# A hybrid attention layer: q and k rows in the order (d, part), sums inverted once per batch, products of probs by values in one burst

**Profile.** The page is one execution under the profiler, slowest core; times in us unless marked ns, Lnnn a source line. Parts: engine busy times, 40 slices in busy tenths (PEclk is TensorE's granted clock), DMA queues, the critical chain, the costliest instruction groups (busy, mean ns, idle before and its releaser), DMA issues. The chain is left out here.

```text
span 2013.0 us, 31666 instructions
## 1 busy us (share of the span) xinstructions
PE 1493.7 (74%) x10596; PEld 1077.7 (54%) x10596; DVE 1091.9 (54%) x1899; ACT 781.1 (39%) x1279; POOL 265.7 (13%) x316
## 2 busy tenths in 40 slices
PE   6847766676667777667667644469998899978999
PEld 5734433343335544334334323357887777756887
DVE  6645544444428755344445438875656566645444
ACT  3204433443441224344344341125555344424554
POOL 3000100100102201010010013330000222211000
PEclk8867877777888858677777776769999899988999
DMA  8952222222225532222222223100000000000000
GB/s 291 354 215 93 90 87 95 91 83 92 90 75 184 197 107 100 87 89 80 92 91 82 89 82 105 62 21 0 1 0 0 4 1 0 0 1 11 22 21 32
DMA packets 65505, 161.97 MB, mean 80 GB/s; under 512 B 6432, under 2 KB 16288, under 8 KB 64160
## 3 DMA queue, kind: packets, MB, share of 16 engines
q1 hardware_dynamic: 55200, 127.58, 17.4%
q0 software_dynamic: 10240, 33.56, 5.1%
HBM read 93.49 MB, written 67.11 MB: 80 GB/s over the span
## 5 line engine op out<-in xcount | busy, mean ns | idle before, releaser
L677 DVE TENSOR_REDUCE attn_block_max<-bank 128x4 f32<-128x512 f32 x640 | 414.2, 683 | 366.8 <-PE bank L732 361.6
L651 ACT ACTIVATE attn_probs<-bank 128x512 f32<-128x512 f32 x640 | 355.2, 597 | 561.3 <-PE bank L732 558.4
L752 PE MATMUL bank<-q,k 49*128 49x512 f32 (+3 forms) x1024 | 343.1, 416 | 278.0 <-DMA q<-attn_shift_rows 187.8
L739 PE MATMUL bank<-k,q 48*128 48x512 f32 (+3 forms) x1024 | 367.5, 448 | 22.2 <-PEq L275 16.0
L1324 PE MATMUL bank<-xt_sb,ffn_w 128*128 128x512 f32 (+1 forms) x1536 | 372.4, 403 | 5.1 <-POOL ffn_w L1208 5.1
L752 PEld LDWEIGHTS bank<-q,k 49*128 49x128 f32 x1024 | 189.5, 219 | 343.7 <-DMA q<-attn_shift_rows 151.4
L1324 PEld LDWEIGHTS bank<-xt_sb,ffn_w 128*128 128x128 f32 x1536 | 292.2, 192 | 75.3 <-POOL ffn_w L1208 5.3
L1268 DVE TENSOR_TENSOR ffn_acc<-ffn_acc,ffn_relu 128x512 f32<-128x512 f32 x224 | 154.2, 691 | 178.7 <-ACT ffn_relu L1230 178.7
L1230 ACT ACTIVATE ffn_relu<-bank,ffn_bias_e,ffn_share 128x512 f32<-128x512 f32 x224 | 174.3, 778 | 151.3 <-PE bank L1324 151.3
L732 PE MATMUL bank<-later,pick 64*128 64x128 bf16 (+2 forms) x1280 | 224.4, 264 | 0.0
L732 PE MATMUL bank<-earlier,pick 64*128 64x128 bf16 (+2 forms) x1280 | 217.2, 258 | 0.0
(11 more groups left out here) (146 smaller groups left out, 1707.8 us busy)
## 6 DMA issues: line engine op xcount, KB each, us to landing
k<-k_parts SPq DMA_DIRECT2D x128, 192.0 KB
q<-q_parts SPq DMA_DIRECT2D x128, 192.0 KB
attn_v<-v_ones POOLq DMA_DIRECT2D x64, 256.0 KB, 7.2
weighed<-attn_raw POOLq DMA_DIRECT2D x64, 256.0 KB, 6.2
q_parts<-qkv_out_parts SPq DMA_DIRECT2D x16, 512.0 KB, 4.8
k_parts<-qkv_out_parts SPq DMA_DIRECT2D x16, 512.0 KB, 4.1
v_ones<-qkv_v SPq DMA_DIRECT2D x8, 1024.0 KB, 7.0
q_parts<-conv_out_parts SPq DMA_DIRECT2D x16, 512.0 KB, 3.2
```

The costliest lines, as they stand in the source:

```text
L651: act.activation(probs[r % 2][:, u, :], exp_bank[bank_of(u)][:, :], ACT.Exp, scale=SCALE).then_inc(s_exp_read, 1)
L677: dve.tensor_reduce(out, blocks, AX.X, ALU.max).then_inc(s_max_read, 1)
L739: pe.matmul(max_bank[bank_of(u)][:, c:c + w], q[r][at:at + ROWS, h, qt * P:(qt + 1) * P], k[r][at:at + ROWS, h, 0:w], start=(c == 0), stop ...
L752: pe.matmul(exp_bank[bank_of(u)][:, c:c + w], k[r][at:at + ROWS + 1, h, kt * P:(kt + 1) * P], q[r][at:at + ROWS + 1, h, kt * P:S], start=( ...
```

**Starting point.**

| | before |
|---|---|
| time, median of 3 runs | 2022.04 us |
| the profiled execution's time | 2014.66 us |
| its span in the trace | 2013.0 us |
| mean granted TensorE clock | 0.824 |
| TensorE busy | 1493.7 us, 74% |
| VectorE busy | 1091.9 us, 54% |
| ScalarE busy | 781.1 us, 39% |
| GpSimd busy | 265.7 us, 13% |
| transfers | 161.97 MB, mean 80 GB/s |

**Computes.**

```python
qkv = layernorm(x) @ Wqkv_w.T + Wqkv_b
ctx = causal_attn(q, k, v)              # softmax(q k^T / 4) v by head
conv_out = conv1d(ctx.T, conv_w, padding=1) + conv_b    # 3 taps
q2 = conv_out.T.reshape(b, s, 16, 16)
ctx2 = causal_attn(q2, k, v)            # the same k and v
x = x + (ctx2 @ out_w.T + out_b)
```

**Modification.** The rows of q and k in a buffer are ordered by channel and then by part, and no longer by part and then by channel; both have the same order, so the scores are the same sums. The products of probs by values of a group, which stood behind units 2, 5 and 8, all stand behind unit 5. The sums of a batch are loaded once as 128 x 64 elements, inverted within the attention's loop and stored; the next stage loads the inverses, repeated over 16 rows each, and GpSimd multiplies by them. The last batch's sums are inverted at the head of the next stage. The instruction stream's loops are cut to fit this (the batch numbers in `BY_BATCH`).

```diff
+        self.inverse = nc.dram_tensor("inverse", [B, P, H * S // P], F32, kind="Internal").ap()
...
-WEIGH_AT = {2: (0,), 5: (1, 3), 8: (2,)}
+RING = NG
+WEIGH_AT = {5: (0, 1, 3, 2)}
 TURN_AT = 3
+BY_BATCH = (RING + 2, 5)
...
+def sums_of(weighed, b):
+
+    return weighed[bass.ds(NG * b, NG), :, 1, 0].rearrange("g h (n t) -> (g h) n t", t=H * S // P)
...
             for i in range(TILES):
                 rows = src[:, first + i * ROWS_OUT:first + (i + 1) * ROWS_OUT, :]
                 sp.dma_start(dst[r][TILE * i:TILE * i + ROWS, :, :].rearrange("c h t -> c (h t)").bitcast(F32),
-                             rows.rearrange("s (d h) t -> s d (h t)", h=PER_TILE)).then_inc(self.s_loaded[r], 16)
+                             rows.rearrange("s (d h) t -> d s (h t)", h=PER_TILE)).then_inc(self.s_loaded[r], 16)
...
+        s_sums, s_inverse, s_inverse_out = sem("sums"), sem("inverse"), sem("inverse_out")
+        sums = sb("sums", [P, H * S // P])
...
+        def ends_batch(i, r, after):
+
+            return r == after and not (isinstance(i, int) and i < RING)
...
-                each_group(pool, step)
+                    if ends_batch(i, r, 1):
+                        for s in s_weighed:
+                            pool.wait_ge(s, 16 * 2 * turn)
+                        if not (isinstance(turn, int) and turn == 1):
+                            pool.wait_ge(s_inverse_out, 16 * (turn - 1))
+                        pool.dma_start(sums[:, :], sums_of(sh.weighed, turn - 1)).then_inc(s_sums, 16)
+                    if ends_batch(i, r, 3):
+                        pool.wait_ge(s_inverse, turn)
+                        pool.dma_start(sh.inverse[turn - 1], sums[:, :]).then_inc(s_inverse_out, 16)
+                each_group(pool, step, *BY_BATCH)
                 store_weighed(GROUPS - 1, GROUPS - 1)
-                for s, value in weighed:
+                for s, value in weighed + [(s_inverse_out, 16 * (B - 1))]:
                     pool.wait_ge(s, value)
...
                     if far:
-                        maxima(i + 2, r + 2, range(2, UNITS))
-                each_group(dve, step)
+                        maxima(i + 2, r + 2, range(2, UNITS // 2))
+                    if ends_batch(i, r, 2):
+                        wait_apart(dve, s_sums, 16 * turn)
+                        dve.reciprocal(sums[:, :], sums[:, :]).then_inc(s_inverse, 1)
+                    if far:
+                        maxima(i + 2, r + 2, range(UNITS // 2, UNITS))
+                each_group(dve, step, *BY_BATCH)
...
-        self.sums = [[sb(f"sums{p}{k}") for k in range(KT)] for p in range(2)]
+        self.sums = ctx.enter_context(nc.sbuf_tensor(f"{name}_sums", [P, H * S // P], F32))
+        self.inverse = [[sb(f"inverse{p}{k}") for k in range(KT)] for p in range(2)]
...
         for k in range(KT):
             groups = self.sh.weighed[bass.ds(NG * b + k * (NG // KT), NG // KT)]
-            for n, dst in enumerate((self.ratio[p][k], self.sums[p][k])):
-                sp.dma_start(dst[:, :], groups[:, :, n].rearrange("g h c t -> (g h) c t")).then_inc(self.s_in[p], 16)
-
-    def invert(self, dve, b, p, half):
-        dve.wait_ge(self.s_in[p], 16 * 2 * KT * (half + 1))
+            sp.dma_start(self.ratio[p][k][:, :], groups[:, :, 0].rearrange("g h c t -> (g h) c t")).then_inc(self.s_in[p], 16)
+            rows = self.sh.inverse[b].rearrange("(h n) t -> h (n t)", h=H)[k * (H // KT):(k + 1) * (H // KT), :]
+            sp.dma_start(self.inverse[p][k][:, :], rows.unsqueeze(1).broadcast_to([H // KT, HD, S])).then_inc(self.s_in[p], 16)
+
+    def load_last_sums(self, sp):
+        sp.dma_start(self.sums[:, :], sums_of(self.sh.weighed, B - 1)).then_inc(self.s_sums, 16)
+
+    def invert_last(self, dve):
+        dve.wait_ge(self.s_sums, 16)
+        dve.reciprocal(self.sums[:, :], self.sums[:, :]).then_inc(self.s_inverse, 1)
+
+    def store_last(self, sp):
+        sp.wait_ge(self.s_inverse, 1)
+        sp.dma_start(self.sh.inverse[B - 1], self.sums[:, :]).then_inc(self.s_stored, 16)
+        sp.wait_ge(self.s_stored, 16)
+
+    def multiply(self, pool, b, p, half):
+        pool.wait_ge(self.s_in[p], 16 * 2 * KT * (half + 1))
         for k in range(KT):
-            dve.reciprocal(self.sums[p][k][:, :], self.sums[p][k][:, :]).then_inc(self.s_recip, 1)
-
-    def multiply(self, pool, b, p):
-        for k in range(KT):
-            pool.wait_ge(self.s_recip, KT * b + k + 1)
             wait_apart(pool, self.s_ratio, KT * b + k)
-            pool.tensor_tensor(self.ratio[p][k][:, :], self.ratio[p][k][:, :], self.sums[p][k][:, :],
+            pool.tensor_tensor(self.ratio[p][k][:, :], self.ratio[p][k][:, :], self.inverse[p][k][:, :],
                                ALU.mult).then_inc(self.s_ratio, 1)
...
                 context.load(sp, 1, 1)
+                context.load_last_sums(sp)
+                context.store_last(sp)
...
-                        context.multiply(pool, b + 1, 1 - p)
+                        context.multiply(pool, b + 1, 1 - p, half + p)
...
-                context.invert(dve, 0, 0, 0)
                 for t in range(TAPS):
                     cut = slice(t * D, (t + 1) * D)
                     split_weights(None, dve, raw[:, :, cut], wp[0][:, :, cut], wp[1][:, :, cut],
                                   sh.s_later_w, 48, s_whi, s_wlo, t + 1)
                     if t == 0:
                         context.take_lo(dve, 0, 0)
-
-                def step(b, p, half, first, last):
-                    if not last:
-                        context.invert(dve, b + 1, 1 - p, half + p)
+                context.invert_last(dve)
+
+                def step(b, p, half, first, last):
                     out.low(dve, b, 0)
                     if not last:
...
                 context.load(sp, 1, 1)
+                context.load_last_sums(sp)
+                context.store_last(sp)
                 sp.wait_ge(s_wlo, 2)
...
                 split_weights(None, dve, raw, wp[0][:, :, :], wp[1][:, :, :], sh.s_later_w, 48, s_whi, s_wlo, 1)
                 context.take_lo(dve, 0, 0)
+                context.invert_last(dve)
                 split_weights(None, dve, gate_raw, sh.gate_w[0][:, :, :], sh.gate_w[1][:, :, :],
                               sh.s_later_w, 48, s_whi, s_wlo, 2)
 
                 def step(b, p, half, first, last):
-                    if not last:
-                        context.invert(dve, b + 1, 1 - p, half + p)
                     dve.wait_ge(s_biased, b + 1)
```

More of the change, by code:

```diff
@@ L454 @@
 EARLIER = ((1, slice(0, P), slice(0, P)), (0, slice(0, TILE), slice(TILE, P)))
-RING = NG
 def bank_of(u):
@@ L570, in attention, with each_group @@
         s_weighed = [sem(f"weighed{i}") for i in two]
+        s_sums, s_inverse, s_inverse_out = sem("sums"), sem("inverse"), sem("inverse_out")
         weighed = [(s, 16 * (GROUPS // 2)) for s in s_weighed]
-        def each_group(eng, step, head=2):
+        sums = sb("sums", [P, H * S // P])
+        def each_group(eng, step, head=2, turns=(GROUPS - RING) // RING):
             for i in range(head):
                 step(i, i % RING, i // RING)
-            with eng.Fori(0, (GROUPS - RING) // RING) as t:
+            with eng.Fori(0, turns) as t:
                 for n in range(head, head + RING):
                     step(RING * t + n, n % RING, t + n // RING)
-            for i in range(GROUPS - RING + head, GROUPS):
+            for i in range(RING * turns + head, GROUPS):
                 step(i, i % RING, i // RING)
+        def ends_batch(i, r, after):
+            return r == after and not (isinstance(i, int) and i < RING)
         def there(i, n):
@@ L825, in __init__ @@
         self.sh, self.weighed, self.hi, self.lo = sh, weighed, hi, lo
-        self.sums = [[sb(f"sums{p}{k}") for k in range(KT)] for p in range(2)]
+        self.sums = ctx.enter_context(nc.sbuf_tensor(f"{name}_sums", [P, H * S // P], F32))
+        self.inverse = [[sb(f"inverse{p}{k}") for k in range(KT)] for p in range(2)]
         self.ratio = [[sb(f"ratio{p}{k}") for k in range(KT)] for p in range(2)]
         self.s_in = [sem(f"in{p}") for p in range(2)]
-        self.s_recip, self.s_ratio, self.s_hi, self.s_lo = sem("recip"), sem("ratio"), sem("hi"), sem("lo")
+        self.s_ratio, self.s_hi, self.s_lo = sem("ratio"), sem("hi"), sem("lo")
+        self.s_sums, self.s_inverse, self.s_stored = sem("sums"), sem("inverse"), sem("stored")
     def wait_stores(self, sp):
@@ L905, in _ @@
                 pool.wait_ge(s_zero, 4 * KT)
-                context.multiply(pool, 0, 0)
+                context.multiply(pool, 0, 0, 0)
                 def step(b, p, half, first, last):
                     if not last:
-                        context.multiply(pool, b + 1, 1 - p)
+                        context.multiply(pool, b + 1, 1 - p, half + p)
                 each_batch(pool, step)
```

**Estimate beforehand.** The two attentions, waiting for q behind loads confined to three DMA engines, were taken to set the time. 325 us there plus 45 us for inversions made 370 us off 2022: 1655 us predicted, between 1580 and 1775.

**Outcome.** Faster: a run takes 18.9% less time than it did.

The kernel after takes 1640.14 us (median of 4 runs, 1633.79 to 1652.24); the kernel before took 2025.28 us beside it. The ratio is 0.811, with a 95% interval of 0.8055 to 0.8166. The profiled execution took 1633.79 us, its span is 1631.9 us and its mean granted clock 0.911.

The account below looks back on a forecast made before the run.

Parts of the forecast that it names:

- the gain of the row order: Two attentions: ordering loads (d, part) brings groups from 14.7 to 9.2 us, about 350 us less, 325 after the clock allowance.
- the burst's cost: Attention groups: a burst of sixteen products only moves work within a group, since ScalarE and VectorE hold banks; given nothing.
- three DMA engines: Loads of q and k: three parts outermost, so each load fills three engines and shift rows queue; sixteen with (d, part).
- the share of four: Attention in the kernel before: DMA engines only 0.25 busy, read as four of sixteen, moving 90 GB/s.
- 9.2 us for a group: Attention groups: near the quick group's 8.6 us, in place of 14.7; 5.5 us less in each of 64 groups.
- a clock that might not hold: Both attentions: some 25 us taken off the 350 us gain because the clock may not hold at 1.00.
- the late shift rows: Attention groups: shift rows may still be a little late, one reason for taking 9.2 us a group.
- The inversions: Convolution and output projection: smaller inversions in the attention replace them; 20 plus 35 us gained, minus 10, so 45 us.
- the last batch's way through memory: Inversions term: 10 us taken off its gain for the last batch's way through memory.
- its other side: Attentions stay as they are, burst makes ScalarE and VectorE wait 1.5 us in 64 groups: 2073 us; chance of slower 0.06.

**Why the prediction was right, and which step failed.**

The prediction was 1655 us, 1640.14 us was measured. The main cause was foreseen. That the sum was met so closely is luck, since two errors cancelled: the gain of the row order was put too low, and the burst's cost at nothing.

**The cause of the gain.** The prediction said that each load of q and k ran on three DMA engines, because the three parts were its outermost dimension, and that the new order would spread it over sixteen. That is so, and it is the main cause of the gain. With the row order changed alone, the kernel went from 2020.73 to 1641.34 us, as much as with the whole change; with the order put back alone it took 1987.45 us. With the old order kept and each load cut into one transfer for each part, whose outermost dimension is sixteen rows, it took 1655.39 us, though every row lay where it had been. In stretches of the kernel before in which TensorE worked and loads were under way, the DMA engines were 0.19 busy: three of sixteen. The mean of 0.25, which the prediction gave as the share of four, has in it the short times in which other transfers run on all sixteen. The shift rows of a group were issued behind these loads, TensorE idled 278.0 us ahead of the products that read q, and after the change 27.2 us.

**The size in the attentions.** The prediction took 9.2 us for a group, in place of 14.7, and a gain of 325 us for both attentions, with 25 us off for a clock that might not hold. The row order alone gave 379 us. By the traces 354 of the 372 us between the two spans lie in the attentions, 29 more than forecast, and 18 lie in the stretches before, between and behind them (9, 6 and 3 us), for which the prediction had no term. With the row order alone a group took 8.6 us at a granted clock of 1.00 between 150 and 400 us, and the late shift rows that 9.2 us allowed for didn't come (1.5 us of waiting for them in the whole span). Waiting had cost twice in the kernel before: in a slow group, in which TensorE idled, the granted clock was 0.74 (455.9 to 475.5 us), a mixture of its two clocks of 1.2 and 2.4 GHz, and in the quick group behind it 1.00. The mean was 0.77 over 148 to 560 us.

**The inversions.** 45 us were forecast. Taking the kernel with the row order alone (1641.34 us) against the one that also inverts once per batch but has its products spread (1598.77 us), they are worth 43 us. Their places were less well met: by the traces of these two, 45 us fall behind the projection's first product (35 were forecast) and 12 in the convolution (20 were), and 13 us are lost in the stretches of the two attentions. Ten were forecast as lost, for the last batch's way through memory. But the stretches from an attention's last product by values to the next stage's first product got 7 us shorter, and it was the groups' loops that got 20 us longer; the prediction put no price on the small inversions in them. In these loops VectorE waits 11.4 us in all for the batches' sums (24.1 in the kernel after), and the clock was lower for 20.5 us where with the row order alone it was 1.00 throughout. In the convolution VectorE was freed, but in the kernel after GpSimd then waited 55.2 us in 90 for the transfer of the inverses.

**The step that failed: "The burst of sixteen products moves work within a group; ScalarE and VectorE hold banks to go on with, so I give it nothing."** A group has 32 of these products, not sixteen. With the products spread again and all else of the change kept, the kernel took 1598.77 us, 36 to 41 us less than the 1640.14 of the change. The banks hold out for less than the burst: three units of 0.6 us on ScalarE against a burst of 2.36 us, after which ScalarE had idled 2.28 us and VectorE 1.92 us. ScalarE is busy for some 6 us of a group, so what it loses comes back as waits of TensorE, and the group's pitch grows from 8.53 to 8.80 us. Over 64 groups that is 17 us. The clock accounts for about as much: in the second attention the granted clock was 0.94 with the burst (560 to 820 us) and 0.99 without it (560 to 790 us), and in both attentions together it stood at 1.2 GHz for 61 against 20.5 us, worth some 18 us by what such groups took beyond the others (an estimate). Why it falls more often with the burst isn't shown. With the old row order the waits hid a part of such losses: by one execution of each kernel, burst and inversions together made the attentions 17 us longer there, and 46 us in the new order. The prediction used this very loss for its other side, at 1.5 us a group, and left it out of the likeliest case.

So the measured 1640 us are 2021 less 379 for the row order, less 43 for the inversions, plus 41 for the burst; the prediction had 325, 45 and nothing.

**What to carry to other kernels.**

Look at the DMA share in short stretches while a load is being waited for, and not at its mean over a stage: a share that is a small fraction of the sixteen engines and doesn't rise (0.19 here, with a mean of 0.25) says that the transfer is confined, and the outermost dimension of its access pattern is the first thing to look at. Reorder the rows or cut the transfer so that this dimension is sixteen; the matmul doesn't care in which order its contraction rows lie if both operands agree. When a large wait goes, cost again what was hidden behind it: here a burst that filled TensorE for longer than the banks of ScalarE and VectorE lasted wasn't free once the loads no longer held TensorE up.

**What the runs showed that was not expected.**

Twelve transfers in a group in place of four cost 14 us in all: SyncE issued for 6.0 us of 8.5, one transfer of 64 KB in about 0.46 us by its timeline (5.50 us for twelve), and they landed 2.6 and 3.0 us after their issue in the median.

With the row order alone, the granted clock was 1.00 all through 150 to 400 us, and 0.96 in the kernel after. In the kernel before it was 1.00 in three quick groups and 0.74 and 0.62 in the two slow ones between them (455.9 to 475.5 and 484.1 to 506.5 us).

The same confinement is left in the convolution's loads. The outermost dimension of a load of inverses, and of one of unnormalised outputs, is eight. While little else than these was being moved, ahead of the convolution's first product in the kernel after, half of the engines were busy:

```profile
core 0: us, PE busy (x) PEld busy (x) DVE busy (x) ACT busy (x) POOL busy (x), PEclk, DMA share, GB/s
441.50:449.50 8.00, 0.00 (x0) 0.00 (x0) 0.00 (x0) 0.00 (x0) 0.81 (x1) 0.50 0.51 183
```

GpSimd waits for them. What a split into sixteen would be worth there was not tested.
